# A macaron transformer block: three score banks, one bank for the up product, a later plan of the feed-forwards, and pieces of work moved between engines

**Profile.** One profiled execution on the slowest core, in us unless ns is written; L12 is line 12 of the kernel. 1 busy time (PEld: TensorE's weight loads), 2 busy tenths in 40 slices (PEclk: granted clock), 3 DMA queues, 4 the chain that ended last, 5 costly groups with the idle time before them and its releaser, 6 DMA issues. The chain is left out here.

```text
span 728.9 us, 16671 instructions
## 1 busy us (share of the span) xinstructions
PE 614.3 (84%) x5961; PEld 471.2 (65%) x5961; DVE 573.4 (79%) x1496; ACT 598.0 (82%) x1179; POOL 530.4 (73%) x533
## 2 busy tenths in 40 slices
PE   1779988969999999999998989899868787876756
PEld 0557766747767777777776868777646464645544
DVE  3886678978989898988888889898868686867633
ACT  4255689879999999999999999999888888877822
POOL 1346588777988888888888897978777677765512
PEclk9999999989999999999999999999999898979877
DMA  9600548486859676868678596859586949596510
GB/s 339 177 14 1 89 73 157 77 172 83 173 87 156 122 139 128 134 130 133 144 107 163 103 160 99 167 89 177 94 183 96 180 94 182 96 180 102 110 36 15
DMA packets 311570, 90.42 MB, mean 124 GB/s; under 512 B 301760, under 2 KB 310208, under 8 KB 311488
## 3 DMA queue, kind: packets, MB, share of 16 engines
q1 hardware_dynamic: 310624, 87.06, 64.3%
q10 hardware_dynamic: 864, 2.29, 0.9%
HBM read 9.63 MB, written 4.19 MB: 19 GB/s over the span
## 5 line engine op out<-in xcount | busy, mean ns | idle before, releaser
L1071 POOL TENSOR_TENSOR hid_l<-hid,hid_h 128x512 f16<-128x512 f32 x128 | 149.3, 1167 | 121.4 <-ACT hid_h L691 119.2
L671 ACT ACTIVATE prob<-score_ps,exp_bias,exp_scale 128x256 f32<-128x256 f32 (+1 forms) x512 | 223.2, 509 | 7.8 <-DVE exp_bias L927 7.4
L1066 POOL TENSOR_TENSOR prob_hl<-prob,prob_hl 128x768 f16<-128x768 f32 x128 | 210.5, 1645 | 20.5 <-ACT prob_hl L682 20.2
L405 PE MATMUL down_ps<-tern_down,hid_h 128*128 128x256 f16 x512 | 121.2, 277 | 21.6 <-POOL hid_l L1071 18.8
L405 PE MATMUL up_ps<-xt_hi,tern_up 128*128 128x256 f16 x512 | 127.7, 286 | 6.8 <-DVE tern_up L777 4.5
L405 PE MATMUL up_ps<-xt_lo,tern_up 128*128 128x256 f16 x512 | 127.6, 286 | 0.0
L405 PE MATMUL gate_ps<-xt_hi,tern_gate 128*128 128x256 f16 x512 | 123.6, 280 | 3.7 <-DVE tern_gate L777 2.1
L686 ACT ACTIVATE tanh_b<-up_ps,tanh_scale 128x512 f32<-128x512 f32 x128 | 87.5, 684 | 45.8 <-PE up_ps L405 42.5
L405 PE MATMUL gate_ps<-xt_lo,tern_gate 128*128 128x256 f16 x512 | 123.2, 280 | 0.0
L920 DVE TENSOR_REDUCE score_ps<-score_ps 128x2 f32<-128x512 f32 x128 | 88.5, 692 | 42.1 <-PE score_ps L432 41.8
L405 PE MATMUL down_ps<-tern_down,hid_l 128*128 128x256 f16 x512 | 121.0, 276 | 0.0
(11 more groups left out here) (104 smaller groups left out, 1331.7 us busy)
## 6 DMA issues: line engine op xcount, KB each, us to landing
xs<-x SPq DMA_DIRECT2D x16, 256.0 KB, 2.9
out<-xs SPq DMA_DIRECT2D x16, 256.0 KB, 2.6
raw_w<-prob_hl SPq DMA_TRANSPOSE x128, 3.8
raw_up<-w_up_t ACTq DMA_DIRECT2D x1, 512.0 KB, 5.3
raw_up<-w_up_t SPq DMA_DIRECT2D x1, 512.0 KB, 5.8
raw_gate<-w_gate_t ACTq DMA_DIRECT2D x1, 512.0 KB, 7.4
raw_gate<-w_gate_t SPq DMA_DIRECT2D x1, 512.0 KB, 7.9
raw_down<-w_down_t ACTq DMA_DIRECT2D x1, 512.0 KB, 8.9
```

The costliest lines, as they stand in the source:

```text
L405: mm = pe.matmul(dst, lhs, rhs, start=flags and n == 0, stop=n == len(pairs) - 1, skip_group_check=True)
L671: e = act.activation(prob[:, n % 2, at + j * width:at + (j + 1) * width], score_ps[:, 1 - tile, j * width:(j + 1) * width], ACT.Exp, bias= ...
L1066: pool.tensor_tensor(prob_hl[:, n % 2, 1, :], prob[:, n % 2, :], prob_hl[:, n % 2, 0, :], ALU.subtract).then_inc(prob_l_done, 1)
L1071: pool.tensor_tensor(hid_l[:, n % 2, :, :].rearrange("p m n -> p (m n)"), hid[:, n % 2, :], hid_h[:, n % 2, :, :].rearrange("p m n -> p (m ...
```

**Old kernel.**

| what | value |
|---|---|
| time, median of 3 runs (lowest to highest) | 728.42 us (728.26 to 728.75) |
| profiled execution: its own time, its span | 730.72 us, 728.9 us |
| TensorE matmul busy | 614.3 us (84%) |
| ScalarE busy | 598.0 us (82%) |
| VectorE busy | 573.4 us (79%) |
| GpSimd busy | 530.4 us (73%) |
| mean granted clock of TensorE | 0.956 |

**Task.**

```python
x = x + 0.5 * ffn(layernorm(x), W_up, W_gate, W_down)
x = x + attention(layernorm(x), wq, wk, wv, wo)
x = x + 0.5 * ffn(layernorm(x), W_up, W_gate, W_down)
# ffn: the weights (1024 x 256) are made ternary: clip(round(w / mean|w|), -1, 1) * mean|w|
#      hidden = silu(x @ wu.T) * (x @ wg.T);  out = hidden @ wd.T
# attention: 16 heads of 16, q and k rotated by position, causal softmax, @ v, then @ wo
```

**Change tried.** The plan of the slots: AHEAD goes from 7 to 4, FIRST_FFN from -16 to -15, FFN1_AT from 18 to 6, and every second feed-forward except the last batch's starts four slots later (delay), with its norm. Of the slots from 0 to 137, those without a round were 12, 13 and four of every eight from 90 on (26 in all); they become 1 to 5, 10 to 13 and four of every eight from 102 to 129 (25 in all). score_ps gets a third bank, so the scores of a pair's second half of rows alternate between two banks; up_ps falls from two banks to one. The high parts of v and of the attention rows are made by VectorE instead of ScalarE; the last norm's scaling (xhat) and all norms' variance step go to GpSimd (from ScalarE and VectorE). xt_hi and xt_lo of the last norm get two buffers, laid over raw_up. The order of the pieces in a slot changes on every engine.

```diff
 PAIRS = NBATCH * SLOTS
-FIRST_FFN = -16
-AHEAD = 7
+FIRST_FFN = -15
+AHEAD = 4
 FFN2_AT = 14
-FFN1_AT = 18
+FFN1_AT = 6
+def delay(b):
+    return 4 if b < NBATCH - 1 else 0
...
     plan += [(SLOTS * (b - AHEAD) + FFN1_AT + r, 1, b, r) for b in range(AHEAD, NBATCH) for r in range(ROUNDS)]
-    plan += [(SLOTS * b + FFN2_AT + r, 2, b, r) for b in range(NBATCH) for r in range(ROUNDS)]
+    plan += [(SLOTS * b + FFN2_AT + delay(b) + r, 2, b, r) for b in range(NBATCH) for r in range(ROUNDS)]
...
 OF_BATCH = [("norm2", -8, "a"), ("qk0", -8, "b"), ("qk1", -6, "a"), ("v", -4, "b"),
-            ("attn_t", 10, "b"), ("out_proj", 11, "a"), ("norm3", 13, "b")]
-MISC = sorted([(SLOTS * b + at, place, what, b) for what, at, place in OF_BATCH for b in range(NBATCH)] +
+            ("attn_t", 10, "b"), ("out_proj", 11, "b"), ("norm3", 13, "a")]
+MISC = sorted([(SLOTS * b + at + (delay(b) if what == "norm3" else 0), place, what, b) for what, at, place in OF_BATCH for b in range(NBATCH)] +
...
 NORM_LEAD = {
-    1: {"stats": 4, "mean": 3, "var": 3, "power": 3, "shift": 2, "apply": 1},
-    2: {"stats": 3, "mean": 3, "var": 2, "power": 2, "shift": 2, "apply": 1},
-    3: {"stats": 2, "mean": 1, "var": 1, "power": 1, "shift": 1, "apply": 0},
+    1: {"stats": 4, "mean": 4, "var": 6, "power": 4, "shift": 4, "apply": 2},
+    2: {"stats": 2, "mean": 2, "var": 1, "power": 2, "shift": 2, "apply": 1},
+    3: {"stats": 1, "mean": 1, "var": 12, "power": 2, "shift": 1, "apply": 1},
 }
-XT_BUFS = {1: 2, 2: 1, 3: 1}
+XT_BUFS = {1: 2, 2: 1, 3: 2}
...
+        xt_3 = raw_up[:, :].bitcast(F16)[:, 0:2 * XT_BUFS[3] * NC * SEQ].rearrange("p (a b c n) -> p a b c n", a=2, c=NC, n=SEQ)
+        xt_hi[3], xt_lo[3] = xt_3[:, 0, :, :, :], xt_3[:, 1, :, :, :]
...
         misc_ps = ps("misc_ps", [P, 512])
-        neg_max = score_ps[:, 1, 2 * P:2 * P + 4]
+        neg_max = score_ps[:, 2, 2 * P:2 * P + 4]
         ones = pv_norm[:, :, :, :].rearrange("p m a d -> p (m a d)")
...
-                    turn_rows(b, tile)
-                for n in pair_of(g, 0):
+                for n in pair_of(g, 1):
                     turn_probs(n)
                 if g in FFN_ADD:
                     store(*FFN_ADD[g])
+                for b, tile in events(g, ROW_LO):
+                    turn_rows(b, tile)
...
-            def scores(n):
+            def masked_scores(dst, q, k):
+                pe.matmul(dst[:, :, -P:], ident_b[:, :], mask_b[:, :].rearrange("p (j n) -> p j n", j=2),
+                          start=True, stop=False, skip_group_check=True)
+                return pe.matmul(dst, q, k, start=False, stop=True, skip_group_check=True)
+            def scores_1(n):
                 b, s = divmod(n, SLOTS)
                 if s == 0:
                     for tile in range(NT):
                         pe.wait_ge(stk_loaded[tile], 32 * (b + 1))
-                q = q_stk[:, b % 2, s, :]
-                k = k_pad[:, b % 2, 2 * s:2 * s + 2, :]
-                pe.wait_ge(exp_done[0], n)
-                second = score_ps[:, 0, :].rearrange("p (j n) -> p j n", j=2)
-                pe.matmul(second[:, :, P:2 * P], ident_b[:, :], mask_b[:, :].rearrange("p (j n) -> p j n", j=2),
-                          start=True, stop=False, skip_group_check=True)
-                pe.matmul(second, q[:, P:2 * P], k, start=False, stop=True, skip_group_check=True)
+                if n >= 2:
+                    pe.wait_ge(exp_done[0], n - 1)
+                masked_scores(score_ps[:, n % 2, :].rearrange("p (j n) -> p j n", j=2), q_stk[:, b % 2, s, P:2 * P],
+                              k_pad[:, b % 2, 2 * s:2 * s + 2, :]).then_inc(scores_done[0], 1)
+            def scores_0(n):
+                b, s = divmod(n, SLOTS)
...
                     pe.wait_ge(tern_done, 1)
                 pe.wait_ge(misc_taken, through(f"norm{2 * f - 1}", b))
-                if n >= 2:
-                    pe.wait_ge(silu_done, n - 1)
-                hidden_units(up_ps[:, n % 2, :], tern_up, f, b, r).then_inc(up_done, 1)
...
-                elif name == "attn_t":
-                    split_misc(name, b, attn_h[:, :, :], attn_h_done)
-                elif name == "v":
-                    act.wait_ge(ones_done, 1)
-                    act.wait_ge(misc_written, through(name, b))
-                    act.activation(v_row[:, b % 2, :, 0:HD],
-                                   misc_ps[:, :].rearrange("p (m d) -> p m d", d=HD), ACT.Copy,
-                                   scale=QKV_OUT).then_inc(v_hi_done, 1)
+                    split_misc(name, b, xt_hi[k][:, b % XT_BUFS[k], :, :], X_SCALE, xt_hi_done[k])
...
-            def norm_var(k, b):
-                dve.wait_ge(mean_done[k], 2 * (b + 1))
-                dve.tensor_scalar(var_s[k][:, :, None], mv[k][:, :, 1:2], X_SCALE ** -2, LN_EPS * X_SCALE ** -2,
-                                  ALU.mult, ALU.add).then_inc(var_done[k], 1)
...
+                    dve.wait_ge(misc_written, through(name, b))
+                    dve.tensor_copy(attn_h[:, :, :].rearrange("p c n -> p (c n)"), misc_ps[:, :]).then_inc(attn_h_done, 1)
+                    low_part(b, attn_l[:, :, :], attn_h[:, :, :], 1.0, attn_h_done)
...
+                    dve.tensor_scalar(v[:, :, 0:HD], misc_ps[:, :].rearrange("p (m d) -> p m d", d=HD), QKV_OUT, None,
+                                      ALU.mult).then_inc(v_hi_done, 1)
...
+                pool.wait_ge(mean_done[k], 2 * (b + 1))
+                pool.tensor_scalar(var_s[k][:, :, None], mv[k][:, :, 1:2], LN_EPS, None, ALU.add).then_inc(var_done[k], 1)
...
+            def norm_apply(k, b):
+                pool.wait_ge(shift_done[k], b + 1)
+                for tile in range(NT):
+                    a = pool.tensor_scalar(xhat[k][:, tile, :], x_rows(b, tile * E, E), rstd[k][:, tile:tile + 1],
+                                           shift[k][:, tile:tile + 1], ALU.mult, ALU.add)
+                a.then_inc(xhat_done[k], 1)
```

More of the change, by code:

```diff
@@ L74 @@
 TERN_DOWN_AT = FIRST_FFN + 1
-MAXIMA_AT = FIRST_FFN + 2
-TOPS_AT = FIRST_FFN + 3
-POWERS_AT = FIRST_FFN + 4
+MAXIMA_AT = FIRST_FFN + 0
+TOPS_AT = FIRST_FFN + 1
+POWERS_AT = FIRST_FFN + 2
 SPLIT_LO_AT = FIRST_FFN + 6
 CASTS_AT = FIRST_FFN + 8
-PE_DOWN_AT = FIRST_FFN + 1
-PE_TURN_AT = FIRST_FFN + 3
-PE_SPREAD_AT = FIRST_FFN + 4
+PE_DOWN_AT = FIRST_FFN + 0
+PE_TURN_AT = FIRST_FFN + 1
+PE_SPREAD_AT = FIRST_FFN + 2
 def plan_rounds():
@@ L151, in norms @@
             if what.startswith("norm") and at - NORM_LEAD[int(what[-1])][step] == slot]
+POOL_NORMS = (3,)
 def pair_of(slot, behind):
@@ L237, in macaron_kernel @@
         xhat = {k: sb(f"xhat{k}", [P, NT, E]) for k in (1, 2, 3)}
-        xt_hi = {k: sb(f"xt_hi{k}", [P, XT_BUFS[k], NC, SEQ], F16) for k in (1, 2, 3)}
-        xt_lo = {k: sb(f"xt_lo{k}", [P, XT_BUFS[k], NC, SEQ], F16) for k in (1, 2, 3)}
+        xt_hi = {k: sb(f"xt_hi{k}", [P, XT_BUFS[k], NC, SEQ], F16) for k in (1, 2)}
+        xt_lo = {k: sb(f"xt_lo{k}", [P, XT_BUFS[k], NC, SEQ], F16) for k in (1, 2)}
+        xt_3 = raw_up[:, :].bitcast(F16)[:, 0:2 * XT_BUFS[3] * NC * SEQ].rearrange("p (a b c n) -> p a b c n", a=2, c=NC, n=SEQ)
+        xt_hi[3], xt_lo[3] = xt_3[:, 0, :, :, :], xt_3[:, 1, :, :, :]
         tanh_b = sb("tanh_b", [P, 2, 512])
@@ L365, in turn_rows @@
                 if b >= 2 and tile == 0:
-                    sp.wait_ge(scores_done, SLOTS * (b - 1))
+                    sp.wait_ge(scores_done[0], SLOTS * (b - 1))
+                    sp.wait_ge(scores_done[1], SLOTS * (b - 1))
                 sp.dma_start_transpose(q_stk[:, b % 2, :, cols],
@@ L418, in scores @@
                         pe.wait_ge(stk_loaded[tile], 32 * (b + 1))
-                q = q_stk[:, b % 2, s, :]
-                k = k_pad[:, b % 2, 2 * s:2 * s + 2, :]
-                pe.wait_ge(exp_done[0], n)
-                second = score_ps[:, 0, :].rearrange("p (j n) -> p j n", j=2)
-                pe.matmul(second[:, :, P:2 * P], ident_b[:, :], mask_b[:, :].rearrange("p (j n) -> p j n", j=2),
-                          start=True, stop=False, skip_group_check=True)
-                pe.matmul(second, q[:, P:2 * P], k, start=False, stop=True, skip_group_check=True)
-                pe.wait_ge(exp_done[1], n)
[L429 to L433, removed]
+                if n >= 2:
[4 more added lines that the diff above has]
+                b, s = divmod(n, SLOTS)
+                if s == 0:
+                    pe.wait_ge(stk_loaded[0], 32 * (b + 1))
+                pe.wait_ge(exp_done[1], n)
+                masked_scores(score_ps[:, 2, 0:2 * P].rearrange("p (j n) -> p j n", j=2), q_stk[:, b % 2, s, 0:P],
+                              k_pad[:, b % 2, 2 * s:2 * s + 2, 0:P]).then_inc(scores_done[1], 1)
             def product_v(n):
@@ L537, in slot @@
                 if g < 0:
+                    for n in pair_of(g, 0):
+                        scores_0(n)
+                    for name, b in uses_of(g, "a"):
+                        misc(name, b)
```

(139 more changed lines are left out.)

55 lines of the change are left out of this document (29 added, 26 removed).

**Forecast.** The prediction took ScalarE and TensorE as both near their limits, with TensorE bounding the steady gain once ScalarE is relieved. Sum: 728.4 - 5 (steady) - 4 (later rounds) - 3 (shorter front) = 716 us, range 700 to 733.

**Outcome.** Faster: a run takes 1.5% less time than it did.

The changed kernel takes 717.97 us (median of 4 runs, 716.83 to 718.93), against 728.34 us for the kernel before in the same session. The ratio is 0.9852 with a 95% interval of 0.9833 to 0.9871, so 10.4 us less. The profiled run took 716.83 us, 1.1 us under its median, and that of the kernel before 730.72 us, 2.4 us over its own; so the two profiles differ by 13.9 us and not by 10.4.

A forecast was written before the change was run, and what follows sets the result against it.

The forecast's parts named there:

- The steady stretch: Slots from 200 to 500 us, 4.76 us each: TensorE, 94% busy, allows only 1 to 2%, 4 to 7 us gained.
- The mechanism, ScalarE's load: Per batch, two scalings and two high parts leave ScalarE, 2.4 of 38 us; taken as 5% of its load.
- The third score bank: Scores in the steady slots: TensorE starts the next ones without waiting for the exponentials; no separate size given.
- The risk on the other side: Each slot: TensorE waits for silu with one up bank, GpSimd becomes the limit; 0.1 us more, about 741 us; slower 0.17.
- The later plan: Eight slots without a round move from the end to the start, where pairs are as latency-bound; 4 us gained.
- one slot less in front: Before the first pair, the plan is one slot shorter; 3 us gained.
- a round put late is nearly free: Late slots, round every other time: all engines have gaps, v's product waits 18.7 us, so an added round costs almost nothing.
- The end: The stretch from 680 us, 48.90 us long, keeps its shape; no gain or loss counted.
- The plan's 7 us: Two gains from the plan: 4 us for moving eight slots without a round to the start, 3 us for the shorter front.

**Why the prediction was right in its time and wrong in its terms.**

716 us were forecast, with a range of 700 to 733, and 718.0 were measured. The main cause of the measured outcome is the work moved off ScalarE, that is the high parts of v and of the attention rows, which VectorE now makes, and the last norm's scaling, which GpSimd now makes: with this work alone put back on ScalarE the kernel took 729.6 us, as much as the 728 to 729 us of the kernel before, so all of the gain needs it. But it pays only in the new arrangement: the kernel before with the same moved work took 734.4 us.

**The steady stretch, forecast at 5 us, bounded by TensorE.** The direction was right and the size near: the stretch from pair 16 to pair 88 took 7.6 us less. TensorE's matmuls went from 94.25 to 96.01 us busy of 100, so there was a little more room than the 1 to 2% that the forecast read from that share; overlapped spans make it a poor measure of what is left.

**The mechanism, ScalarE's load.** The forecast took 5% off ScalarE's load and expected VectorE and GpSimd at 91 to 93%. These sizes came: from 300 to 400 us ScalarE's busy time went from 95.38 us of 100 in slots of 4.78 us to 91.87 in slots of 4.68, 5.8% less a slot, and VectorE and GpSimd stood at 92.68 and 92.25. What failed is that one number stood for all of the moved work. The two moved scalings at 590 ns and the two high parts at 621 and 597 ns are each about 1.2 us of ScalarE's time a batch, so by mean load they should be worth the same. With only the high parts back on ScalarE the kernel took 727.1 us, 9.1 of the 11.6 us that all the moved work is worth, and ScalarE was busy 91.15 us of 100, no more than in the faster kernel. The scaling's share was 2.5 us, with overlapping intervals.

The record shows two differences between the pieces and does not part them. The first is a hand-over: with a high part made by ScalarE and a low part made by VectorE from the same bank, VectorE waited 0.61 us a batch for v and 0.55 us for the attention rows, and TensorE, which can't write the shared bank before both parts are taken, waited 3.5 us of 300 for v's low part instead of 0.2. The scaling reads and writes SBUF and has no such hand-over. The second is the place: the high parts fall in slots where ScalarE has 0.00 and 0.68 us to spare, and delay hidden's high part, for which GpSimd waited 15.1 us of 300 instead of 8.4; the scaling falls where ScalarE has 1.56 us to spare.

The move paid although the instruction is longer on VectorE, 683 to 685 ns against ScalarE's 597 to 621. By the Trainium skill, Perfetto Trace Analysis, Optimizing Scalar/DVE Operations, an operation on PSUM has an access overhead of about 125 ns on VectorE and about 51 on ScalarE. The order of the two engines agrees with the trace, whose means are 64 and 86 ns apart. The size is not shown by these rows, as each duration holds the work on 512 elements a partition beside the overhead.

**The third score bank, expected to let TensorE go on.** The wait named in the forecast did go: TensorE waited 18.1 us of 300 for the exponentials before it could write the next scores, and 2.1 us in the changed kernel (200 to 500 us; the first line is from the kernel before):

```profile
PEld score_ps L430 <- ACT prob L671: 18.1, 53, 0.4
...
PEld score_ps L426 <- ACT prob L682: 2.1, 8, 0.3
```

But with the moved work put back no such wait is listed either, and that kernel gained nothing; so the bank with the new plan and orders gives no time without the moved work. What it is worth in an order made for two banks stays open. With one score bank taken away in the new order, which is not made for two, the kernel took 758.0 us.

**The risk on the other side.** The forecast named TensorE's wait for silu with a single up bank, and GpSimd as the new limit, at 741 us. Neither came. Up waited for silu 1.9 us in the whole span, and GpSimd, busy 92.25 us of 100, held TensorE less than before: TensorE waited for hidden's low part 6.5 us of 300, against 9.4. The danger was VectorE's dense slots: in the kernel before with the moved work, which took 734.4 us, the attention rows' two parts, two residual additions and the statistics stood in one stretch without a gap, and TensorE waited 6.5 us of 300 for the norm's low part and 5.7 us for that of the attention rows. The forecast looked at VectorE's mean share, 88 going to 91 to 93%, and a mean hides such a slot. In the changed kernel the output projection stands at the later place of its slot. With that alone undone it took 737.6 us, 19.6 more, as TensorE waited 4.9 us of 300 for the low part of the attention rows and 4.8 for that of v. In the kernel before with the moved work, the later place, with the last norm's statistics one slot later, brought 734.4 down to 731.7 us, and the wait for the norm's low part stayed at 5.8 us. So the place of the projection is one part that was shown. That the four slots of delay and the new place of the norm are the rest is argued from that remaining wait, and was not isolated.

**The later plan, forecast at 4 us, and one slot less in front, 3 us.** This step failed. The new plan, banks and orders without the moved work took 729.6 us, no gain at all. The early part is there: from pair 0 to 16, 78.1 us fell to 68.9, as nine of those slots hold no round where two had held none. It was given back later, 1.7 us in the steady stretch, 4.0 from pair 88 to 127 and 3.9 behind pair 127. That a round put late is nearly free holds only roughly: the changed kernel does six more rounds from slot 88 to 127 in the same time as before (175.0 and 175.3 us), but with the help of the moved work; without it the stretch took 179.3 us. The shorter front was worth 1.0 us: pair 0 came at 88.0 instead of 89.0 us, and up to pair 0 VectorE waited 11.0 us before and 11.2 us after for the first batches of x, which a shorter plan doesn't touch.

**The end, forecast to keep its shape.** It grew from 42.2 to 46.1 us, and by the same with the moved work put back on ScalarE, so the growth is the plan's. The chain of work that ended last in the changed kernel, in order of time:

```profile
674.45 1.09 POOL xhat L1069 x2
...
675.68 1.10 PE misc_ps L513 x4
676.80 0.61 ACT raw_up L649
677.43 0.70 DVE raw_up L896
678.18 1.89 PE up_ps L418 x8
680.07 1.71 PE gate_ps L418 x8
681.77 0.46 PE misc_ps L513 x4
682.23 0.87 PE up_ps L418 x8
```

This is batch 14: its last norm and second feed-forward now start in slots 128 to 133, behind the last pair, and stand before and between the last batch's attention rows (misc_ps at 681.77) and its norm. Before, those four rounds were done by slot 129.

So the time was right by luck: the sum came out because misses of opposite sign met. The plan's 7 us were worth nothing by themselves, and the moved work was worth 11.6 us where 5 had been put down. By the stretches of the profiles, which add up to 13.9 us for the moved work, it gave 9.3 us in the steady one and 4.3 from pair 88 to 127.

**What to carry to other kernels.**

Do not price moved work by an engine's mean load: 1.2 us a batch of ScalarE's work was worth 9.1 us in one place and about 2.5 us in another. Look for two things, which were not separated here: whether the piece stands in a hand-over, where two engines work on one PSUM bank in turn before TensorE gets it back, and whether the engine has time to spare in that slot. Look at the engine that takes the work over in the same way, since a share of 88% hides a slot with none to spare, and give the product that reads its result a later place in the slot. Pieces of one arrangement are hard to price one at a time: the plan, the bank or the place of the projection, each put back alone in the changed kernel, cost 74, 40 and 20 us, more than the 10 that the whole change had brought.

**What the runs showed of the hardware.**

With GpSimd and VectorE busy 92 and 93 us of 100 instead of 87 and 88, their large instructions took no longer: the split of the probabilities 1646 ns before and after, and silu 681 and 682 ns. The Trainium skill, GPSIMD Engine Reference, Specifications, says that GpSimd shares its SBUF interfaces with VectorE, with contention when VectorE runs an instruction with two SBUF inputs or in a two-port mode; in this kernel silu, hidden and the parts made from the banks read one input from PSUM, and no slowing shows in these rows. The same table gives GpSimd no access to PSUM, and every GpSimd row of the changed kernel reads and writes SBUF; of the moved pieces only the scaling could go there.

The granted clock of TensorE stayed at 1.00 from 160 to 560 us, where TensorE was almost always busy, and was 0.76 from 640 to 680 us in the changed kernel and 0.82 in the one before, where it had gaps. Each of these is a mean over its stretch of two levels, 2.4 GHz (1.00) and 1.2 GHz (0.50). The means over the span, 0.953 after and 0.956 before, differ too little to explain the gain.
